# A ternary 3x3 convolution with group norm: the last block's seeds, its residual add, and the variance of each group

## The edit

- The last block's seeds go to the banks of products 3 and 1 of that block (`B_M31`), which ScalarE has copied out by then, and so do not wait for the outer rows of the block before. Products 0 and 5 of that block are signalled one by one.
- The last block has no accumulating DMA. ScalarE reads its two outer rows one by one, VectorE adds `x` to the two inner rows together and to each outer row, and SyncE stores it in three parts.
- The sum of squares is no longer averaged over the group by matmuls of its own. ScalarE adds the terms (`spreads`: four activations of 128x1 an image) and one f32 matmul averages their sum; the constant `group_avg_px` goes.

The diff, without the declarations of the tile `spread` and the new semaphores and the counts that follow from them:

```diff
@@ -215,6 +222,14 @@
             def store(k):
                 c, image, j = place_of(k)
                 slot = k % YSLOTS
+                if k == BLOCKS - 1:
+                    rows_out = out[c, :, image, j].rearrange("p (r e) -> p r e", r=TILE)
+                    sp.wait_ge(inner_added, 1)
+                    sp.dma_start(rows_out[:, 1:3], Y[:, slot, 1:3]).then_inc(stored[slot], 16)
+                    for n, r in enumerate((0, TILE - 1)):
+                        sp.wait_ge(outer_added, n + 1)
+                        sp.dma_start(rows_out[:, r], Y[:, slot, r]).then_inc(stored[slot], 16)
+                    return
                 sp.wait_ge(added[slot], 16 * (k // YSLOTS + 1))
                 sp.dma_start(out[c, :, image, j],
                              Y[:, slot].rearrange("p r e -> p (r e)")).then_inc(stored[slot], 16)
@@ -244,21 +260,17 @@
             pool.memset(ones16[:, :], 1.0).then_inc(consts_made, 1)
             pool.memset(eps[:, :], EPS).then_inc(consts_made, 1)
             pool.memset(group_avg[:, :], 1.0 / GROUP_CH).then_inc(consts_made, 1)
-            pool.memset(group_avg_px[:, :], 1.0 / GROUP_CH / PIXELS).then_inc(consts_made, 1)
-            at = 6
-            for g in (group_avg, group_avg_px):
-                g_view = g[:, :].rearrange("p (g e) -> p g e", e=GROUP_CH)
-                pool.wait_ge(consts_made, at)
-
-                pool.affine_select(out=g_view, in_=g_view, compare_op=ALU.is_ge, fill=0.0, base=0,
-                                   pattern=[[-GROUP_CH, P // GROUP_CH], [0, GROUP_CH]],
-                                   channel_multiplier=1).then_inc(consts_made, 1)
-                pool.wait_ge(consts_made, at + 1)
-                pool.affine_select(out=g_view, in_=g_view, compare_op=ALU.is_ge, fill=0.0, base=GROUP_CH - 1,
-                                   pattern=[[GROUP_CH, P // GROUP_CH], [0, GROUP_CH]],
-                                   channel_multiplier=-1).then_inc(consts_made, 1)
-                at += 2
-            for k in range(BLOCKS):
+            g_view = group_avg[:, :].rearrange("p (g e) -> p g e", e=GROUP_CH)
+            pool.wait_ge(consts_made, 5)
+
+            pool.affine_select(out=g_view, in_=g_view, compare_op=ALU.is_ge, fill=0.0, base=0,
+                               pattern=[[-GROUP_CH, P // GROUP_CH], [0, GROUP_CH]],
+                               channel_multiplier=1).then_inc(consts_made, 1)
+            pool.wait_ge(consts_made, 6)
+            pool.affine_select(out=g_view, in_=g_view, compare_op=ALU.is_ge, fill=0.0, base=GROUP_CH - 1,
+                               pattern=[[GROUP_CH, P // GROUP_CH], [0, GROUP_CH]],
+                               channel_multiplier=-1).then_inc(consts_made, 1)
+            for k in range(BLOCKS - 1):
                 c, image, j = place_of(k)
                 slot = k % YSLOTS
                 pool.wait_ge(relu_made, k + 1)
@@ -337,6 +349,19 @@
                 act.activation(edge(GB, 0, TILES - 1), x_edge(slot, 2, TILES - 1), ACT.Identity,
                                bias=mean[:, h:h + 1], scale=-1.0).then_inc(edges_made, 1)
 
+
+            def spreads(i):
+                act.wait_ge(dev_made, 2 * i + 2)
+                act.wait_ge(squared, 4 * i + 4)
+                for part in range(2):
+                    if part:
+                        act.wait_ge(spread_step, 2 * i + 2)
+                    for h in range(HALVES):
+                        ins = act.activation(spread[:, part, h:h + 1], squares[:, part, h:h + 1], ACT.Identity,
+                                             scale=1.0 / PIXELS,
+                                             bias=spread[:, 0, h:h + 1] if part else dev2[:, h:h + 1])
+                        ins.then_inc(spread_made if part else spread_step, 1)
+
             def deviation(i):
                 act.wait_ge(var_avg, i + 1)
                 act.activation(std[:, :], PS[:, B_STATS, VAR_AT:VAR_AT + HALVES], ACT.Sqrt, bias=eps[:, :]
@@ -371,7 +396,18 @@
                 act.wait_ge(y12_made, k + 1)
                 c = k % 2
                 rows = Y[:, k % YSLOTS, 1:3]
-                act.activation(rows, rows, ACT.Relu, bias=bias[:, c:c + 1], scale=alpha[:, :])
+                ins = act.activation(rows, rows, ACT.Relu, bias=bias[:, c:c + 1], scale=alpha[:, :])
+                if k == BLOCKS - 1:
+                    ins.then_inc(inner_relu_made, 1)
+
+
+            def relu_last_outer():
+                k = BLOCKS - 1
+                c = k % 2
+                for n, (bank, r) in enumerate(((B_M31, 0), (B_M31 + 1, TILE - 1))):
+                    act.wait_ge(m0_done if n == 0 else m05_done, 1 if n == 0 else BLOCKS)
+                    act.activation(Y[:, k % YSLOTS, r], PS[:, bank, 0:NPOS], ACT.Relu, bias=bias[:, c:c + 1],
+                                   scale=alpha[:, :]).then_inc(outer_relu_made, 1)
 
             def relu_outer(k):
                 act.wait_ge(m05_done, k + 1)
@@ -410,6 +447,7 @@
             group_mean(1)
             channel_squares(3, 0)
             channel_squares(3, 1)
+            spreads(1)
             for u in range(2, UNITS + 1):
                 ka, kb, before = 2 * u - 5, 2 * u - 4, 2 * u - 6
                 ahead = u + 2
@@ -438,6 +476,8 @@
                 if ahead < UNITS:
                     channel_squares(ahead, 0)
                     channel_squares(ahead, 1)
+                    if u % 2:
+                        spreads(ahead // 2)
                 if ka >= 0:
                     relu_outer(ka)
             for k in range(2 * UNITS - 3, BLOCKS):
@@ -445,7 +485,7 @@
                 relu_inner(k - 1)
                 relu_outer(k - 1)
             relu_inner(BLOCKS - 1)
-            relu_outer(BLOCKS - 1)
+            relu_last_outer()
 
         @block.vector
         def _(dve):
@@ -623,12 +663,15 @@
                 dve.wait_ge(qd_made, k + 1)
                 dve.scalar_tensor_tensor(Y[:, slot, 1], q, 2.0, d,
                                          ALU.mult, ALU.add).then_inc(y12_made, 1)
-                if k:
+                y0, y3 = B_Y0, B_Y3
+                if k == BLOCKS - 1:
+                    y0, y3 = B_M31, B_M31 + 1
+                elif k:
                     dve.wait_ge(relu_made, k)
                 else:
                     dve.wait_ge(banks_open, 1)
-                dve.tensor_tensor(PS[:, B_Y0, 0:NPOS], p, s, ALU.add)
-                dve.scalar_tensor_tensor(PS[:, B_Y3, 0:NPOS], q, 8.0, d,
+                dve.tensor_tensor(PS[:, y0, 0:NPOS], p, s, ALU.add)
+                dve.scalar_tensor_tensor(PS[:, y3, 0:NPOS], q, 8.0, d,
                                          ALU.mult, ALU.add).then_inc(seeds_made, 1)
 
             def first_image():
@@ -727,6 +770,14 @@
                 serve(2 * u - 4)
             for k in range(2 * UNITS - 3, BLOCKS):
                 serve(k)
+            k = BLOCKS - 1
+            c, image, j = place_of(k)
+            x_rows, y_rows = X[:, (HALVES * image + c) % XSLOTS, j], Y[:, k % YSLOTS]
+            dve.wait_ge(inner_relu_made, 1)
+            dve.tensor_tensor(y_rows[:, 1:3], y_rows[:, 1:3], x_rows[:, 1:3], ALU.add).then_inc(inner_added, 1)
+            for n, r in enumerate((0, TILE - 1)):
+                dve.wait_ge(outer_relu_made, n + 1)
+                dve.tensor_tensor(y_rows[:, r], y_rows[:, r], x_rows[:, r], ALU.add).then_inc(outer_added, 1)
 
         @block.tensor
         def _(pe):
@@ -743,11 +794,8 @@
                 stats(NEG_AT, HALVES, [(group_avg[:, :], neg_mean[:, :])]).then_inc(neg_avg, 1)
 
             def group_var(i):
-                pe.wait_ge(dev_made, 2 * i + 2)
-                pe.wait_ge(squared, 4 * i + 4)
-                stats(VAR_AT, HALVES, [(group_avg[:, :], dev2[:, :]),
-                                       (group_avg_px[:, :], squares[:, 0]),
-                                       (group_avg_px[:, :], squares[:, 1])]).then_inc(var_avg, 1)
+                pe.wait_ge(spread_made, 2 * i + 2)
+                stats(VAR_AT, HALVES, [(group_avg[:, :], spread[:, 1, :])]).then_inc(var_avg, 1)
 
             def product(k, i, bank, fresh):
                 v, c = k // 2, k % 2
@@ -799,10 +847,14 @@
                 if k % 4 == 0:
                     pe.wait_ge(lo_out_made, k // 2 + 2)
                 pe.wait_ge(seeds_made, k + 1)
+                if k == BLOCKS - 1:
+                    product(k, 0, B_M31, False).then_inc(m0_done, 1)
+                    product(k, 5, B_M31 + 1, False).then_inc(m05_done, 1)
+                    return
                 product(k, 0, B_Y0, False)
                 product(k, 5, B_Y3, False).then_inc(m05_done, 1)
 
-            pe.wait_ge(consts_made, 10)
+            pe.wait_ge(consts_made, 7)
             zeros = Z[:, 0, 0, 0, 0]
             pe.matmul(PS[:, B_Y0, 0:NPOS], ones16[:, :], zeros[:, 0:NPOS], start=True, stop=True)
             pe.matmul(PS[:, B_Y3, 0:NPOS], ones16[:, :], zeros[:, 0:NPOS], start=True, stop=True
```

(15 more changed lines are left out.)

## What the kernel has to compute

```python
def reference(x, W, b):
    t = 0.7 * mean(abs(W))
    alpha = sum(abs(W) where abs(W) > t) / count(abs(W) > t)
    w_q = alpha * sign(sign(W + t) + sign(W - t))          # -1, 0 or 1, times alpha
    g = group_norm(x, groups=32, eps=1e-5)                 # 8 channels and 56x56 pixels to a group
    return x + relu(conv3x3(g, w_q, padding="SAME") + b)
```

## Baseline

| what | before |
|---|---|
| median of 3 runs | 857.9 us |
| the profiled execution's own time | 856.67 us |
| its span | 854.9 us |
| TensorE matmuls busy | 783.0 us (92%) |
| VectorE busy | 765.2 us (90%) |
| ScalarE busy | 556.5 us (65%) |
| from 300 to 400 us: TensorE, VectorE, ScalarE busy | 100.00, 96.45, 72.10 us |
| idle of ScalarE before the 64 readings of the outer rows (L379) | 152.9 us |
| idle of TensorE before the last block's products 0 and 5 (at 837.25) | 2.19 us |
| last two accumulating transfers issued (L265) | 836.39 and 842.69 us |
| a store of 784 KB, issue to landing, median | 3.5 us |
| bytes of the last store moved (slices of 0.3 us) | 852.0 to 854.1 us |
| granted TensorE clock, mean | 0.985 |

### One profiled run, no edit

One profiled execution on the slowest core, in us unless ns is written; L12 is line 12 of the kernel. 1 busy time (PEld: TensorE's weight loads), 2 busy tenths in 40 slices (PEclk: granted clock), 3 DMA queues, 4 the chain that ended last, 5 costly groups with the idle time before them and its releaser, 6 DMA issues.

```text
span 854.9 us, 11861 instructions
## 1 busy us (share of the span) xinstructions
PE 783.0 (92%) x4755; PEld 468.5 (55%) x4755; DVE 765.2 (90%) x878; ACT 556.5 (65%) x650; POOL 58.2 (7%) x78
## 2 busy tenths in 40 slices
PE   3053999999999999999999999999999999999992
PEld 1022565656565655656565655656565655655551
DVE  4996999999999999999999999999999999998330
ACT  5677777767766667668776667667776667443221
POOL 1000000000000000000000000000000000000000
PEclk9997999999999999999999999999999999999998
DMA  8023467777786767777787766777877767555656
GB/s 336 0 88 130 116 181 203 211 209 221 189 225 193 204 171 196 209 205 220 189 226 203 207 166 193 207 204 217 224 190 210 207 172 195 123 130 136 150 141 160
DMA packets 23671, 157.27 MB, mean 184 GB/s; under 512 B 2752, under 2 KB 2752, under 8 KB 19520
## 3 DMA queue, kind: packets, MB, share of 16 engines
q0 software_dynamic: 9216, 51.38, 33.8%
q1 hardware_dynamic: 14400, 105.13, 32.1%
HBM read 105.12 MB, written 51.38 MB: 183 GB/s over the span
## 4 chain that ended last, share of the span: by engine, by line
PE 89%; DVE 7%; issue 1%; DMA 1%; ACT 1%; POOLq 0%; POOL 0%; SPq 0%; DVEq 0%; ACTq 0%
PE PS L764 87%; PE PS L736 1%; DMA Z<-w 1%; DVE Z L590 1%; DVE Y L471 1%; DVE GB L540 1%; DVE GB L549 0%; DVE U L582 0%; DVE filt L468 0%; DVE U L572 0%; DVE U L575 0%; DVE U L586 0%; DVE U L462 0%; DVE U L569 0%; ACT unread L312 0%
## 5 line engine op out<-in xcount | busy, mean ns | idle before, releaser
L764 PE MATMUL PS<-Z,filt 128*128 128x392 f16 (+1 forms) x4608 | 766.7, 328 | 27.1 <-DVE Z L590 15.4
L764 PEld LDWEIGHTS PS<-Z,filt 128*128 128x128 f16 x4608 | 450.3, 98 | 335.5 <-issue 19.7
L590 DVE SCALAR_TENSOR_TENSOR Z<-U,scale,Z 128x3136 f16<-128x3136 f32 (+1 forms) x66 | 168.9, 2586 | 1.7 <-ACT Z L348 1.7
L379 ACT ACTIVATE Y<-PS,bias,alpha 128x784 f32<-128x784 f32 x64 | 64.3, 1004 | 152.9 <-PE PS L764 152.9
L348 ACT ACTIVATE Z<-U,scale 128x3136 f16<-128x3136 f32 (+1 forms) x66 | 141.2, 2185 | 12.2 <-DVE U L586 6.1
L367 ACT ACTIVATE M<-PS 128x784 f32<-128x784 f32 x64 | 52.1, 814 | 96.7 <-PE PS L764 96.7
L265 POOL DMA_DIRECT2D Y<-x x64 | 55.4, 866 | 784.4 <-ACT Y L379 772.8
L312 ACT ACTIVATE unread<-X,neg_mean 128x1568 f32<-128x1568 f32 x64 | 102.2, 1597 | 3.3 <-ACT unread L312 0.4
L295 ACT ACTIVATE X<-X 128x3136 f32<-128x3136 f32 x32 | 89.8, 2808 | 0.0
L616 DVE TENSOR_TENSOR PS_sum<-M,PS 128x784 f32<-128x784 f32 x64 | 61.7, 964 | 23.3 <-PE PS L764 23.3
L374 ACT ACTIVATE Y<-Y,bias,alpha 128x784 f32<-128x784 f32 x64 | 66.1, 1032 | 0.6 <-DVE Y L624 0.6
(11 more groups left out here) (83 smaller groups left out, 264.6 us busy)
## 6 DMA issues: line engine op xcount, KB each, us to landing
X<-x SPq DMA_DIRECT2D x32, 1568.0 KB, 7.6
Y<-x POOLq DMA_DIRECT2D x64, 784.0 KB, 7.1
out<-Y SPq DMA_DIRECT2D x64, 784.0 KB, 3.5
Z<-w SPq DMA_DIRECT2D x3, 768.0 KB, 5.8
bias<-b SPq DMA_DIRECT2D x1, 1.0 KB, 16.2
```

The costliest lines, as they stand in the source:

```text
L379: act.activation(Y[:, k % YSLOTS, 0:TILE:TILE - 1], PS[:, B_Y0:B_Y3 + 1, 0:NPOS], ACT.Relu, bias=bias[:, c:c + 1], scale=alpha[:, :]).then ...
L590: dve.scalar_tensor_tensor(z_rows(slot, 1, h, places), U[:, from_places], scale[:, u // 2 % 2, h:h + 1], z_rows(slot, 0, h, places), ALU.m ...
L764: ins = pe.matmul(PS[:, bank, at:at + e - a], filt[:, i, kw, half, c * P:(c + 1) * P], Z[:, slot, part, half, PLACE[i], a:e], start=fresh ...
```

## Measured

Change in run time: -1.3%.

| what | before | after |
|---|---|---|
| median of 4 runs | 857.91 us (857.76 to 858.66) | 846.43 us (846.11 to 846.90) |
| ratio, 95% interval | | 0.9865 (0.9848 to 0.9882) |
| the profiled execution's own time | 856.67 us | 846.57 us |
| its span | 854.9 us | 844.4 us |
| TensorE matmuls | 4755, busy 783.0 us | 4691, busy 773.1 us |

The kernel is 11.5 us faster by the medians and 10.5 us by the spans. TensorE lost 64 small matmuls, ScalarE gained 16 us of work, and VectorE stayed as it was.

A forecast was written before the change was run, and what follows sets the result against it. TensorE, 100% busy, was taken to bound the loop. From 857.9 us the prediction took 6.3 (loop) and 6.0 (end) and added 0.9 (start): 846.5 us, range 844.0 to 850.0.

The forecast's parts named there:

- The loop: Loop, TensorE's stream: four passes on the squares leave it, 0.45 us in each of 14 images, 6.3 us gained.
- ScalarE's four steps in the loop: Loop: the added steps are off TensorE's path, because ScalarE idles before each reading of the outer rows.
- The start: Start: four added ScalarE steps stand before the edges VectorE waits for, then TensorE waits; about 0.9 us lost.
- The end: Last block: no accumulating transfer, stores queue behind the one issued at 843.15, span closes 5.8 us later; 6.0 us gained.
- the earlier last products: End: seeds need no wait, TensorE ends about 2 us earlier, but those 2 us are not added to the gain.
- the small row stores: End: the last block's small row stores could land late, a reason given for the range 844.0 to 850.0.
- The rival that ScalarE's steps would make TensorE stall: Loop: steps delay the outer banks' release about 1 us in each of 14 images; 860.5 us; chance of slower 0.03.

## Afterwards

### Why the prediction was right

The prediction gave 846.5 us (844.0 to 850.0), and 846.43 was measured. The main cause of the gain is twofold and nearly even. In the loop, four f32 passes an image left a stream that never waits: 6.26 us. At the end, the last block no longer passes through an accumulating transfer, whose store was issued 8.54 us after it (842.69 to 851.23): 5.87 us. The start gave about 1.1 us back.

- The loop, where one engine was said to set the pace: 14 images at 0.45 us, 6.3 us, were forecast, and the stretch from the loop's first mean matmul to VectorE's first sum of the last block became 732.46 - 726.20 = 6.26 us shorter. That TensorE alone bounds it was tested both ways: with the variance computed as before, and with four passes that nothing reads put back beside ScalarE's new steps, the loop took 732.46 us both times. A pass cost 0.45 / 4 = 0.112 us although it moves only two columns. The Trainium skill, page TensorE: Matmul & The Clock Gate, section LDWEIGHTS (loading the stationary operand), gives a weight load by its number of columns; an estimate by that rule is 128 / 1.2, about 107 ns, for 128 columns. The spacing of 0.112 us here agrees, though the trace writes each of these f32 loads down as 0.19 us long, overlapping the next. That the load is what sets a pass's cost was not tested by a run.
- ScalarE's four steps in the loop: they were said to be off the path, and they are: with the four passes in TensorE's stream the loop took the same 732.46 us with ScalarE's steps and without them. Between 105 and 800 us ScalarE was busy 472.7 us before the change and 485.6 us with both the steps and the passes, and its waits for TensorE before the outer rows fell from 130.2 to 109.7 us, so the steps went into idle time.
- The start: 0.9 us was forecast from two steps of 0.48 us, and 1.07 us was lost up to TensorE's restart. The four steps took 0.90 us (75.03 to 75.93), as forecast. What the term left out is that the first of them started 0.28 us after the start of the reading of the squares' accumulator, where the edge had started 0.10 us after it: 0.18 us. With these four steps moved behind the edges, the restart came after 73.20 us, as before the change (73.21), so the path was named rightly and its term was 0.2 us too small. The profiled execution lost another 0.49 us between the restart and the loop, which was not forecast; that stretch varied from 13.51 to 14.31 us over the kernel before, the changed one and six variants of it, and is not shown to be the change's.
- The end: 6.0 us was forecast, from a last block whose stores queue behind the store of the block before it, issued at 843.15, with the span closing 3.7 + 2.1 us later. In the changed kernel that store was issued at 838.60 and the span closed 5.8 us later, at 844.4, after the bytes of both blocks had run one behind the other for 4.1 us. The end, from VectorE's first sum of the last block to the end of the span, became 5.87 us shorter. That the earlier last products add nothing was also right: with the seeds' banks put back, TensorE ended 2 us later and the span stayed at 844.4 us. With the accumulating transfer put back and the seeds left early, the end was 21.32 us instead of 23.68 before: there the earlier seeds do count. The two parts bring 2.4 and 6.1 us singly and 5.9 together, and must not be added.
- The Trainium skill, page DMA: Bandwidth & Descriptors, section Anatomy of one DMA — SWDGE (gpsimd) path, says of transfers issued by GpSimd that the fixed cost is dominated by "completion latency". The stores here are issued by SyncE, and the trace shows no such dominance for them: 0.8 us passed from an issue to its first bytes (838.60 to 839.4) and 0.8 to 1.0 us from the last bytes to the end of the span. The latter held before the change, after it, with the accumulating transfer put back, and with the inner rows' store issued first, whether the last store was of 784 or 196 KB. So the small row stores did not land late, which the range had allowed for. What moved the end was the place in the queue: with the store of the two inner rows issued ahead of the store of the block before, the end took 17.09 us instead of 17.81.
- The fit to 0.1 us is partly luck. By the terms as measured in the traces the spans differ by 10.5 us and the medians by 11.5. The terms for the loop, the end and the start as forecast come to 11.4 us, and 10.5 us of that is what the traces show, 0.49 us of the difference being the stretch behind the restart. The profiled execution of the kernel before was the fastest of its four (856.67 against a median of 857.91), the changed kernel's was an ordinary one (846.57 against 846.43). Where its other executions lost about 1 us was not traced and stays open.

The rival that ScalarE's steps would make TensorE stall about 1 us in each of 14 images (860.5 us) did not come about: TensorE shows no wait between 100 and 820 us. Its sum was also off. It was to eat the loop's 6.3 us and 14 us more, which gives 866.8 us; 860.5 is the forecast with 14 us added.

### What to carry to other kernels

In a stage where one engine is never idle, count what the smallest instructions add to its stream, from the start of one to the start of the next big one. A pass of two columns in f32 cost 0.11 us here, and moving the sum to an engine with idle time gave all of it back. Look separately at the start, where the same added steps may stand on the path: put behind what another engine waits for, they cost nothing here. At an end with a queue of transfers, find the store whose wait ends last and what is queued behind it; work that is ready before that moment earned nothing here by being ready sooner.

### What the runs showed of the hardware

- TensorE's granted clock came back late after a pause. In the changed kernel it fell to 0.50 (1.2 GHz) while TensorE waited 5.36 us, between 73 and 76 us, and stayed there through the wait of 9.73 us behind it. It was 1.00 (2.4 GHz) again from about 91 us, 4.5 us after TensorE's restart at 86.39. These are stretches of TensorE (length, busy us and count, clock, DMA share, GB/s):

```profile
70.00:76.00 6.00, 0.72 (x6) 0.82 0.00 0
76.00:80.00 4.00, 0.59 (x2) 0.50 0.00 0
...
90.00:91.00 1.00, 1.00 (x5) 0.57 0.00 0
91.00:92.00 1.00, 1.00 (x8) 1.00 0.00 0
```

  The moment varied over five kernels (the changed one and four variants) with the same wait of 9.73 us: the same 72 products took 13.57 to 14.31 us.
- A plain store issued while an accumulating transfer was moving waited for most of it. With nothing beside it a store's first bytes moved 0.8 us after its issue. With the last block's accumulating transfer put back, the store of the block before was issued at 838.46 and moved nothing before 842.4; with the inner rows' store issued first, at 833.36, that store moved nothing before 837.3. Both waits were 3.9 us. These lines give what each queue moved in 838.46 to 842.3 us and in 833.36 to 837.2 us (packets, MB, share of the 16 engines); q0 is the accumulating transfer, and q1, SyncE's queue, has no line:

```profile
q0 software_dynamic: 105, 0.66, 93.9%
q0 software_dynamic: 108, 0.68, 95.5%
```

- The other way round, an accumulating transfer started late beside a store that was already moving. In the kernel before, the last one was issued at 842.69 and its first bytes moved near 845.85, 3.2 us later, against 1.55 us for the one ahead of it (836.39 to 837.94). From 843.9 to 845.8 us only the store moved bytes (the line below). Its own 784 KB then took 5.1 us, little more than the 4.9 us of the one ahead, and the store beside it took 4.5 us instead of 2.1. So 8.54 us passed from that transfer's issue to its landing, against 6.76 us for the one ahead.

```profile
q1 hardware_dynamic: 88, 0.55, 102.2%
```

- The issues of small stores took longer, one after another. In the changed kernel's end SyncE's four issues started at 838.60, 838.97, 839.45 and 840.41 us and took 0.33, 0.43, 0.92 and 1.23 us, with all rows ready since 835.84 and no semaphore left to wait for. Why was not tested. The bytes ran without a gap all the while, so no cost of it shows in the span.
